# Four same-node matrices of an edge group built by one broadcast tensor_tensor instead of four tensor_scalars

## The edit

In each of the three edge stages one tensor_tensor per group compares the keys of all four tiles with the four key columns, broadcast along the free axis, and writes the whole of S for the group. It stands ahead of the loop that builds the four carry matrices, which stay tensor_scalars. Before, the two kinds alternated.

```diff
@@ attention stages (1 and 2) @@
                     need(dve, agg_mm, (ga - 1) * ET)
+                    dve.tensor_tensor(S[:, a2, :, :], keys[:, a2, :].rearrange("p (j e) -> p j e", j=ET),
+                                      kc[:, a2, 1:].unsqueeze(2).to_broadcast([P, ET, P]), ALU.is_equal)
                     for j in range(ET):
                         kj = keys[:, a2, j * P:(j + 1) * P]
-                        dve.tensor_scalar(S[:, a2, j, :], kj, kc[:, a2, j + 1:j + 2], None, ALU.is_equal)
                         o = dve.tensor_scalar(cm[QUAD:, a2, j, :], kj[QUAD:, :], kc[QUAD:, a2, j:j + 1],
                                               c["e127"][QUAD:, :], ALU.is_equal, ALU.mult)
                     o.then_inc(S_ready, 1)
@@ GCN stage @@
                     need(dve, agg_mm, (g - 1) * ET)
+                    dve.tensor_tensor(S[:, p2, :, :], keys[:, p2, :].rearrange("p (j e) -> p j e", j=ET),
+                                      kc[:, p2, 1:].unsqueeze(2).to_broadcast([P, ET, P]), ALU.is_equal)
                     for j in range(ET):
                         kj = keys[:, p2, j * P:(j + 1) * P]
-                        dve.tensor_scalar(S[:, p2, j, :], kj, kc[:, p2, j + 1:j + 2], None, ALU.is_equal)
                         o = dve.tensor_scalar(cm[QUAD:, p2, j, :], kj[QUAD:, :], kc[QUAD:, p2, j:j + 1],
                                               c["e127"][QUAD:, :], ALU.is_equal, ALU.mult)
                     o.then_inc(S_ready, 1)
```

## What the kernel has to compute

```python
def gt_layer(edge_index, embeds, qT, kT, vT, ln_s, ln_b):      # called twice
    rows, cols = edge_index
    q = (embeds[rows] @ qT); k = (embeds[cols] @ kT); v = (embeds[cols] @ vT)   # 8 heads of 16
    expAtt = exp(clip(einsum('ehd,ehd->eh', q, k), -10.0, 10.0))
    attNorm = segment_sum(expAtt, rows, num_segments=n)[rows]
    att = expAtt / (attNorm + 1e-08)
    agg = segment_sum((att[..., None] * v).reshape(-1, d), rows, num_segments=n)
    return layernorm(agg + embeds) * ln_s + ln_b

# third edge stage (GCN), with a self loop on every node
z_local = segment_sum(XW[src] * (dinv[src] * dinv[dst])[:, None], dst, num_segments=n) + b_gcn
z_global = beta / n * (H @ (H.T @ H) @ W_V)
x = x + l2_normalize_rows(relu(z_local + z_global))
```

## Baseline

| what | value |
|---|---|
| time, median of 3 | 5107.43 us (5106.27 to 5114.58) |
| span of the profiled execution | 5107.2 us |
| busy: PE, DVE | 4068.1 us (80%), 3742.1 us (73%) |
| busy: ACT, POOL | 2796.6 us (55%), 2873.5 us (56%) |
| building S, attention 1 and 2 together (L1397) | 122.1 us, x392 |
| building S, GCN stage (L1979) | 58.8 us, x196 |
| the chain that ended last, by engine | POOL 8%, issue 5%, PE 3%, DVE 1% of the span |

### One profiled run, no edit

The page is one execution under the profiler, slowest core; times in us unless marked ns, Lnnn a source line. Parts: engine busy times, 40 slices in busy tenths (PEclk is TensorE's granted clock), DMA queues, the critical chain, the costliest instruction groups (busy, mean ns, idle before and its releaser), DMA issues. The chain is left out here.

```text
span 5107.2 us, 82410 instructions
## 1 busy us (share of the span) xinstructions
PE 4068.1 (80%) x18257; PEld 3059.4 (60%) x18257; DVE 3742.1 (73%) x13690; ACT 2796.6 (55%) x7488; POOL 2873.5 (56%) x4025
## 2 busy tenths in 40 slices
PE   7885477778777677667649988998889997988887
PEld 2464366677666555555536666666567774666665
DVE  7996599999999566556636766766569995766665
ACT  0253477777777444434424544554479995545443
POOL 0277455555555577777667777777510005777775
PEclk9998799999999766666667887888799997998988
DMA  1132543344433222222222222222246664333332
GB/s 29 33 99 67 96 143 137 138 142 142 138 137 134 83 57 60 58 57 57 52 59 80 78 80 78 79 79 81 61 154 215 215 217 122 88 97 100 101 103 74
DMA packets 273086, 513.31 MB, mean 101 GB/s; under 512 B 88750, under 2 KB 128986, under 8 KB 272826
## 3 DMA queue, kind: packets, MB, share of 16 engines
q1 hardware_dynamic: 188154, 329.63, 20.3%
q0 software_dynamic: 84672, 181.14, 13.0%
HBM read 303.09 MB, written 223.76 MB: 103 GB/s over the span
## 5 line engine op out<-in xcount | busy, mean ns | idle before, releaser
L1280 POOL DMA_INDIRECT src_rows<-embed,gather_idx x392 | 402.0, 1025 | 184.0 <-issue 116.8
L1497 ACT COPY carry<-ps_a 32x136 f32<-32x136 f32 x392 | 103.6, 264 | 672.7 <-PE ps_a L1588 665.6
L1280 POOL DMA_INDIRECT dst_rows<-embed,gather_idx x392 | 376.4, 960 | 119.5 <-issue 119.5
L1083 PE MATMUL ps_x<-w2c,e1T 128*128 128x256 f32 (+1 forms) x782 | 226.0, 431 | 237.2 <-DVE x L917 236.6
L1046 PE MATMUL ps_hth<-r,rw 128*128 128x256 f32 x1564 | 376.7, 393 | 0.6 <-ACT rw L979 0.6
L1797 PE MATMUL n_ps_z<-n_wsum,n_hT 128*128 128x256 f32 x1564 | 359.3, 380 | 0.0
L1046 PEld LDWEIGHTS ps_hth<-r,rw 128*128 128x128 f32 x1564 | 313.6, 201 | 48.8 <-ACT rw L979 1.4
L1586 PE MATMUL ps_a<-vals,same_src 128*128 128x136 f32 x784 | 237.7, 396 | 104.7 <-ACT carry L1497 61.7
L1083 PEld LDWEIGHTS ps_x<-w2c,e1T 128*128 128x128 f32 (+1 forms) x782 | 152.5, 209 | 280.8 <-issue 258.3
L1797 PEld LDWEIGHTS n_ps_z<-n_wsum,n_hT 128*128 128x128 f32 x1564 | 287.4, 190 | 33.6 <-DVE n_hT L1718 0.3
L1628 PE MATMUL ps_kv<-qkv,cT 128*128 128x256 f32 x784 | 284.6, 528 | 15.0 <-DVE vals L1403 7.7
(11 more groups left out here) (258 smaller groups left out, 12879.5 us busy)
## 6 DMA issues: line engine op xcount, KB each, us to landing
embed<-e SPq DMA_DIRECT2D x260, 198.0 KB, 2.8
x_rows<-x SPq DMA_DIRECT2D x130, 396.0 KB, 2.9
n_x_in<-x_rows SPq DMA_DIRECT2D x130, 396.0 KB
xt<-in_x_dram SPq DMA_DIRECT2D x130, 384.0 KB
out_dram<-n_o_sb SPq DMA_DIRECT2D x130, 384.0 KB
keys<-sorted_key_rows SPq DMA_DIRECT2D x98, 256.0 KB, 3.5
krow<-key_rows SPq DMA_DIRECT2D x49, 256.0 KB, 3.2
hrow<-key_rows SPq DMA_DIRECT2D x49, 256.0 KB, 3.5
```

Of the source, the lines that this page charges most:

```text
L1083: o = pe.matmul(ps_x[0:p, j, :], e1T[:, mg % 2, j, 0:p], c["w2c"][:, :], start=True, stop=True)
L1280: pool.indirect_dma_start(tile[:, slot, j, :], None, source[:, :], bass.IndirectOffsetOnAxis(idx[:, islot, kind, j:j + 1], 0)).then_inc(lo ...
L1497: nc.scalar.copy(carry[QUAD:, j, :], ps_a[QUAD:, j, 0:VW]).then_inc(carry_ready, 1)
```

## On the chip

Run time stayed within half a per cent, up by 0.42%.

The changed kernel takes 5126.90 us (median of 5 runs, 5123.5 to 5144.81), the kernel before 5107.43 us: a ratio of 1.0042, 95% interval 1.003 to 1.0053. It is slower, by about 20 us. The profiled execution has a span of 5121.7 us, 14.5 us over that of before.

What follows compares the result with a forecast made beforehand. The prediction took GpSimd's stream of indirect DMAs to bound the edge stages, so little of VectorE's 82 us would count; 3 us from shorter GpSimd waits gave 5107 - 3 = 5104 us, range 5088 to 5114 us.

Steps and rivals of the forecast that it cites:

- what VectorE saves: Edge-stage groups: four 311 ns tensor_scalars replaced by one 683 ns tensor_tensor; 0.56 us less per group, 82 us over 147 groups.
- VectorE's time is not on the path: Edge stages: little of the 82 us shortens the end; VectorE's idle stretch grows from 4.3 to about 4.9 us a step.
- nothing moves to another engine: Edge stages: carry matrices and every matmul stay as they are, and no work shifts off VectorE; no time given.
- GpSimd's semaphore waits for VectorE: Attention 2's stores: 7 waits, 42.5 us, each at most 0.56 us shorter; 4 to 12 us over the stages, 3 taken.
- a way to faster: Source-row gathers: if VectorE holds up GpSimd's issues, 392 slow ones lose 65 ns each, 25 us, 5082 us; chance 0.25.
- the way to slower: Destination-row gathers: VectorE's new timing brings 392 fast ones to 1025 ns as well, 25 us, 5132 us; chance 0.10.

## Afterwards

### Why the prediction was wrong

Forecast were 5104 us (no change, range 5088 to 5114); the kernel took 5126.9 us, a ratio of 1.0042 (1.003 to 1.0053).

**The main cause.** GpSimd's indirect DMA issues set the length of the edge stages, and the new instruction holds them. It is one 0.69 us piece that reads keys and key columns both from SBUF; an issue that starts inside it waits for its end. One store of attention 1 that began 0.27 us into it took 1.27 us instead of 0.98 us. In the profiled executions 70 issues started under the new instruction and lost 289 ns each, 20.3 us in all; under the tensor_scalars of before it was 49 issues and 1.2 us. VectorE's other instructions that read two SBUF tensors now met fewer issues (22.9 us lost, 30.0 before), so the issues together grew by some 13 us, and the span by 14.5 us; the medians are 19.5 us apart. With the instruction run twice per group the kernel took a ratio of 1.0079 to before and the issues lost 34.9 us under it. With its second operand in PSUM, in attention 1, 28 issues started under it and lost 0.4 ns each, and the stores of that stage fell from 1034 to 1004 ns.

The stages show it too. Below is, for one profiled execution of each kernel, the time from the start of a stage's first gather to the end of its last, and what issues lost in all three stages under the instructions that build the same-node matrices:

| kernel | attention 1, us | attention 2, us | GCN, us | lost, us |
|---|---|---|---|---|
| before | 812.2 | 1011.1 | 793.2 | 1.2 |
| tensor_scalars, all ahead of the carry matrices | 810.9 | 1010.4 | 794.8 | 1.9 |
| one tensor_scalar of 0.49 us per group | 814.4 | 1011.7 | 795.7 | 5.7 |
| changed, second operand in PSUM in attention 1 | 812.8 | 1012.8 | 801.5 | 8.4 |
| changed | 816.7 | 1015.2 | 798.3 | 20.3 |
| changed, instruction twice | 823.6 | 1021.0 | 805.6 | 34.9 |

The more was lost, the longer the three together, from 2616.5 us before to 2630.2 us changed and 2650.2 us with the instruction twice; the new order alone left them at 2616.1 us. GCN with the PSUM operand in attention 1 and GCN of the changed kernel are the same code and are 3.2 us apart, so a difference of that size in one stage says little. GpSimd's index copies also grew, in attention 1 from 31.0 to 34.5 us, but the new order alone brought them to 34.4 us there and cost no time.

**Right: what VectorE saves.** Forecast were 82 us less for the matrices; it was 78.8 us. VectorE as a whole was busy 122.6 us less. The rest comes from the carry matrices, which the prediction took to stay as they are: now one behind the other, they overlap. Four took 1.22 us in a row though each is recorded with 380 ns, and all of them together took 175.0 us in place of 220.7.

**Right: VectorE's time is not on the path.** Its idle stretch in a step of attention 1 grew, from 4.29 to 4.79 us. With tensor_scalars in the new order (all four ahead of the carry matrices) VectorE was busy 94.6 us less than before, and the time was the same (ratio 1.0006, 0.9996 to 1.0016). That also clears the new order.

**Wrong: the step "nothing moves to another engine".** The sum took the length of GpSimd's issues as given and counted only GpSimd's semaphore waits for VectorE, at 3 us saved. That wait, at attention 2's stores, hardly changed (42.5 to 46.2 us), while the issues became 13 us longer. The two engines also meet without a semaphore, and such a meeting shows in no list of waits, only as a longer issue. The rows that the prediction rested on had the sign of it: the source-row gathers took 1025 ns and the destination-row gathers 960 ns. The timeline before shows why one of them is long:

```profile
2214.65 0.68 DVE L1418 TENSOR_TENSOR emb<-avg,src_rows 128x512 f32<-128x512 f32 x1
...
2215.04 1.14 POOL L1280 DMA_INDIRECT src_rows<-embed,gather_idx  x1 [0.30 <-issue]
...
2216.49 0.95 POOL L1280 DMA_INDIRECT src_rows<-embed,gather_idx  x1 [0.30 <-issue]
```

The gather at 2215.04 us began under an addition of two SBUF tiles and took 1.14 us, the next one began under no such addition and took 0.95 us. The prediction did name a hold by VectorE, as a way to faster (chance 0.25) and, reversed, to slower (0.10), both of 25 us. But it left the hold out of its sum and did not ask which instruction stands beside a long issue; its own change adds one that reads two SBUF tensors.

**Half right: the way to slower.** It was named as GpSimd's issues growing, 25 us to 5132 us. That the size is near is luck: the issues named, the destination-row gathers of attention, moved by 5 ns where 65 were feared; the growth is in the stores of attention 1 (1002 to 1034 ns), the second gather of GCN (972 to 995 ns) and the stores of attention 2 (1001 to 1013 ns), where the new instruction happens to fall.

**What the length has to do with it.** One tensor_scalar of 0.49 us over the whole group, with one SBUF tensor read, also held issues, 51 of them by 111 ns each, and the kernel stood at 1.0014 (1.0005 to 1.0024). The four short ones of before cost next to nothing for two reasons that the traces show: of 0.29 us, little is left when an issue is held, and where such an instruction began 0.05 to 0.10 us ahead of the issue, as 33 did, it was mostly the one held (0.34 us on average instead of 0.29 us).

The Trainium skill, page "SBUF — State Buffer", section "Who interferes with whom", says that VectorE and GpSimd share one pair of SBUF ports, which VectorE needs with two SBUF inputs (against GpSimd work that reads SBUF) or in a two-port mode of tensor_scalar or copy, and that whoever comes first has it for the whole instruction. The traces agree in the main: issues were held under two SBUF inputs (289 ns each), not with one of them in PSUM (0.4 ns), and with the one tensor_scalar of 0.49 us who started first held the other; whether it ran in a two-port mode no run shows. They differ where the issue was first: a tensor_scalar that it held ended 0.46 us after the issue began, though the issue took 0.98 us. The same section infers that a tensor_tensor leaves the issuing of DMAs alone; here the measurement decides against it, 20.3 us lost.

**What stays open.** Single executions differ by some 10 us to either side. Attention 2 as a whole, up to the end of its last store, grew by 7.5 us, but only 4.1 us of that (1011.1 to 1015.2) came before the end of its last gather. The rest is its end, where TensorE is busy for most of the time (104.7 of 122.1 us before, 110.3 of 125.5 us after) and its mean granted clock, between its two levels of 1.2 and 2.4 GHz, was 0.80 of full speed before and 0.74 after. With the tensor_scalars in the new order, where no issue is held for long, this end took 130.4 us at 0.74. So its length goes with the clock of the execution rather than with the held issues; what set the clock there isn't shown. Over whole executions the mean granted clock was the same before and after (0.842 to 0.847). With the one tensor_scalar of 0.49 us, issues lost 4.5 us more under it than under the four of before. Its ratio of 1.0014 is 7.2 us, with an interval of 2.6 to 12.3 us, so whether shifted meetings with the additions have a part in it isn't settled.

### What to carry to other kernels

Where GpSimd's indirect DMAs set the time, count beside VectorE's busy time which of its instructions read two SBUF tensors, and how long each is: one merged instruction of 0.69 us cost more than four of 0.31 us, though VectorE itself saved 79 us. An operand in PSUM took the hold away at the same length. To find such meetings, take the issues that are longer than their group's usual and look at what the other engine was running when they began; no list of waits has them.

### What the runs showed of the hardware

- An indirect DMA issue that starts while VectorE runs an instruction with two SBUF tensors is held: the store at 2211.33 us began under one that ran to 2211.75 us, took 1.27 us instead of 0.98 us and so ended 0.85 us after it. In the changed kernel the 20 issues that began in the last 0.14 us of the new instruction lost 5 ns at most. An instruction of the same 0.69 us with its second operand in PSUM did nothing of the kind (28 issues, 0.4 ns each). Before the change, 344 issues that began under any instruction with a PSUM operand lost 10 ns each, no more than the 13 ns of the issues that met none of these.
- The hold works both ways: a 0.49 us tensor_scalar with one SBUF tensor read that began 0.09 us ahead of an issue was itself lengthened to 0.55 us, and one that began 0.10 us ahead lengthened the issue to 1.24 us.
- Four 32x128 tensor_scalars, each with two scalars read from SBUF, took 1.22 us back to back, and 0.35 us each when another kind stood between them.
